# A selective scan on one core: the joint projection of a group issued in thirds over three pairs of states

## What was changed

The projection of a group becomes three items of TensorE's order, each a third of its products (for one run of positions: one of the three tiles of the sum): in pair 6 and pair 7 of the step, and in pair 0 of the next. It still takes one place in the order of banks, that of its first third, waits for its bank and its input once there, and signals after the last third. Of the two z products that stood behind it in pair 7 one stays, now between the second third and the last; the other goes to pair 1 of the next step, and the four that follow it go one pair back. The products, their operands and the other engines' programs stay the same.

```diff
--- before.py
+++ after.py
@@ -382,19 +382,25 @@
             if g is not None:
                 items[0].append(("dt", g, 2))
             zs = [("z", s_ + 2, q) for q in range(0 if g is not None else 2, ZQ)] if real(s_ + 2) else []
+            projected = due(s_ - 1, DBC_LEAD)
+            if projected is not None:
+                items[0].append(("dbc", projected, 2))
+                if real(s_ + 2):
+                    items[1].append(("z", s_ + 2, 1))
             for i, z in enumerate(zs):
-                items[min(i if len(zs) == 4 else (0, 1, 1, 2, 3, 4)[i], 7)].append(z)
+                items[min(i + (projected is not None) if len(zs) == 4 else (0, 1, 1, 2, 3, 4)[i], 7)].append(z)
             if (g := due(s_, DBC_LEAD)) is not None:
-                items[7].append(("dbc", g, 0))
+                items[6].append(("dbc", g, 0))
+                items[7].append(("dbc", g, 1))
             if (g := due(s_, BC_LEAD)) is not None:
                 items[7].append(("bc", g, 0))
             if (g := due(s_, DT_LEAD)) is not None:
                 items[7] += [("dt", g, 0), ("dt", g, 1)]
             elif real(s_ + 3):
-                items[7] += [("z", s_ + 3, 0), ("z", s_ + 3, 1)]
+                items[7] += [("z", s_ + 3, 0)] + ([("z", s_ + 3, 1)] if due(s_, DBC_LEAD) is None else [])
             return items
 
-        order = [it for s_ in range(FROM, UNTIL) for p in range(8) for it in bank_items(s_)[p]]
+        order = [it for s_ in range(FROM, UNTIL) for p in range(8) for it in bank_items(s_)[p] if it[0] != "dbc" or it[2] == 0]
         at = {it: i for i, it in enumerate(order)}
 
         def bank_free(pe, i):
@@ -466,8 +472,9 @@
         def _(pe):
             def fill(it):
                 kind, a, q = it
-                i = at[it]
-                bank_free(pe, i)
+                i = at[(kind, a, 0) if kind == "dbc" else it]
+                if kind != "dbc" or q == 0:
+                    bank_free(pe, i)
                 if kind == "z":
                     if q == 0:
                         pe.wait_ge(z_in[a % ZR], 96 * (a // ZR + 1))
@@ -482,14 +489,16 @@
                                                   start=True, stop=True)
                     mm.then_inc(z_mm, 1)
                 elif kind == "dbc":
-                    if a:
+                    if a and q == 0:
                         pe.wait_ge(xg_in, xg_loads[a])
-                    for r, (k, _, n, at_) in enumerate(runs_of[a]):
-                        src = xi_of(a, r)
-                        for u in range(TILES):
-                            mm = nc.tensor.matmul(ps_z[0:DBC, i % 2, at_:at_ + n], s.xp[:, k, u, :], src[:, u, :],
-                                                  start=(u == 0), stop=(u == TILES - 1))
-                    mm.then_inc(dbc_mm, 1)
+                    parts_of = [(r, u) for r in range(len(runs_of[a])) for u in range(TILES)]
+                    n_q = len(runs_of[a])
+                    for r, u in parts_of[q * n_q:(q + 1) * n_q]:
+                        k, _, n, at_ = runs_of[a][r]
+                        mm = nc.tensor.matmul(ps_z[0:DBC, i % 2, at_:at_ + n], s.xp[:, k, u, :], xi_of(a, r)[:, u, :],
+                                              start=(u == 0), stop=(u == TILES - 1))
+                    if q == 2:
+                        mm.then_inc(dbc_mm, 1)
                 elif kind == "dt":
                     pe.wait_ge(dbc_copied, a + 1)
                     for k, _, n, at_ in runs_of[a]:
```

## The computation

```python
B, DM, H, W = (2, 96, 48, 48); E = 192; R, N = (6, 16); L = H * W
xs = jnp.stack([xf, xf[..., ::-1], xt, xt[..., ::-1]], axis=1)        # (B, 4, E, L)
dbc = jnp.einsum('bkcl,krc->bkrl', xs, x_proj_w)                      # the joint projection
dlt, b, c = (dbc[:, :, :R], dbc[:, :, R:R + N], dbc[:, :, R + N:])
dlt = jnp.einsum('bkrl,kdr->bkdl', dlt, dt_proj_w) + dt_proj_b[None, :, :, None]
dlt = jax.nn.softplus(dlt)
dA = dlt[..., None] * A_log[None, :, :, None, :]
phi = jnp.exp(-jnp.cumsum(dA, axis=3))
dbx = dlt[..., None] * jnp.swapaxes(b, 2, 3)[:, :, None] * xs[..., None]
h = phi * jnp.cumsum(dbx / (phi + 1e-12), axis=3)
y = jnp.einsum('bkdln,bknl->bkdl', h, c) + Ds[None, :, :, None]
```

## Baseline

| | us |
|---|---|
| median of three runs | 2418.12 |
| the profiled execution's own time | 2416.6 |
| its span | 2414.8 |
| busy: TensorE / VectorE / ScalarE / GpSimd | 2084.5 / 1984.8 / 1771.5 / 1462.6 |
| granted TensorE clock, mean of the span | 0.935 |
| granted clock in 1044 to 1057, 1057 to 1070, 1070 to 1083 us | 1.00, 0.61, 1.00 |
| VectorE's L821 waiting for L517, in 400 to 1600 us | 72.2, in 59 waits |
| ScalarE's L617 waiting for L490, in the same stretch | 31.7, in 10 waits |
| VectorE's starts of two products each, at 1049.44, 1050.09, 1050.74 us | 0.65 apart |
| TensorE's starts: triangle 1048.80, z 1049.45, triangle 1049.67 | 0.65, then 0.22 |

### Profiler output for the unedited kernel

How to read it: one execution, slowest core, us unless ns; L and a number is a source line. 1 busy time by engine, 2 the same in 40 slices (tenths; PEclk the granted TensorE clock), 3 DMA queues, 4 the chain that set the end, 5 groups by cost and what they waited for, 6 DMA issues and landing times. The chain is left out here.

```text
span 2414.8 us, 31257 instructions
## 1 busy us (share of the span) xinstructions
PE 2084.5 (86%) x8844; PEld 1222.6 (51%) x8844; DVE 1984.8 (82%) x5148; ACT 1771.5 (73%) x2357; POOL 1462.6 (61%) x1340
## 2 busy tenths in 40 slices
PE   6578988889888889989888898888887896799996
PEld 3234544444444444445444444444444552499982
DVE  7379999998998999999999989999995497633337
ACT  2288898888988988888888889889992553433346
POOL 3566986876877868879878778788776000300001
PEclk9779999999999989999999999999999997799997
DMA  2331221221211212212212112112112100103011
GB/s 70 130 72 38 47 59 22 61 57 24 59 46 38 62 34 49 58 36 49 58 23 63 48 30 62 45 38 52 27 31 54 30 1 0 39 1 81 1 46 34
DMA packets 221584, 107.16 MB, mean 44 GB/s; under 512 B 187733, under 2 KB 217485, under 8 KB 219978
## 3 DMA queue, kind: packets, MB, share of 16 engines
q1 hardware_dynamic: 221138, 104.52, 17.6%
q0 software_dynamic: 112, 0.53, 0.1%
q10 hardware_dynamic: 168, 0.12, 0.0%
HBM read 74.90 MB, written 30.21 MB: 44 GB/s over the span
## 5 line engine op out<-in xcount | busy, mean ns | idle before, releaser
L517 PE MATMUL n_ps_s<-s_u,s_tri 128*128 128x384 f32 (+1 forms) x2240 | 989.1, 530 | 139.7 <-DVE s_u L821 138.1
L821 DVE SCALAR_TENSOR_TENSOR s_u<-s_phi,n_bc,n_ps_s 128x192 f32<-128x192 f32 x2336 | 849.4, 403 | 92.8 <-PE n_ps_s L517 92.8
L811 DVE SCALAR_TENSOR_TENSOR s_u<-s_u,n_bc,n_ps_x 127x192 f32<-127x192 f32 x2336 | 850.0, 403 | 6.3 <-ACT s_u L605 5.0
L713 POOL TENSOR_TENSOR n_half<-s_u 127x384 f32<-127x384 f32 x584 | 581.9, 1002 | 259.2 <-DVE s_u L821 245.1
L588 ACT ACTIVATE s_phi<-n_ps_z 128x512 f32<-128x512 f32 x876 | 502.1, 586 | 72.4 <-PE n_ps_z L480 71.2
L517 PEld LDWEIGHTS n_ps_s<-s_u,s_tri 128*128 128x128 f32 (+1 forms) x2240 | 357.1, 197 | 375.1 <-issue 203.9
L600 ACT ACTIVATE s_u<-s_phi,s_eps 127x1024 f32<-127x1024 f32 x438 | 503.2, 1149 | 24.5 <-DVE s_u L811 10.6
L605 ACT ACTIVATE s_u<-s_u 127x1024 f32<-127x1024 f32 x438 | 459.7, 1050 | 4.6
L480 PE MATMUL n_ps_z<-n_ad,n_z 96*128 96x256 bf16 (+3 forms) x1848 | 357.4, 289 | 44.9 <-ACT s_phi L588 28.3
L480 PEld LDWEIGHTS n_ps_z<-n_ad,n_z 96*128 96x128 bf16 (+3 forms) x1848 | 166.6, 102 | 394.5 <-issue 159.3
L717 POOL TENSOR_TENSOR n_half<-n_half 127x384 f32<-127x384 f32 x292 | 316.5, 1084 | 22.9
(11 more groups left out here) (209 smaller groups left out, 2383.7 us busy)
## 6 DMA issues: line engine op xcount, KB each, us to landing
n_z<-zc_scratch SPq DMA_DIRECT2D x876, 47.6 KB, 2.5
zc_scratch<-n_parts SPq DMA_DIRECT2D x54, 381.0 KB, 3.1
n_xg<-xi_scratch SPq DMA_DIRECT2D x14, 762.0 KB, 4.5
s_tw<-in_tw SPq DMA_DIRECT2D x8, 648.0 KB, 4.7
xi_scratch<-s_phi SPq DMA_DIRECT2D x3, 1152.0 KB, 4.2
xi_scratch<-s_u SPq DMA_DIRECT2D x3, 1152.0 KB, 8.2
p_ti<-in_ti SPq DMA_DIRECT2D x8, 432.0 KB, 3.8
s_low<-in_x SPq DMA_DIRECT2D x2, 864.0 KB, 8.8
```

The lines of the kernel that those rows point to most:

```text
L517: nc.tensor.matmul(ps_s[0:ROWS + 1, i % 3, 0:2 * E], tri[0:n, :], xs[0:n, j % B, p * 2 * E:(p + 1) * 2 * E], start=True, stop=True).then_i ...
L713: p_.tensor_tensor(half[:, min(i, 1), :], x[:, 0:2 * E], x[:, 2 * E:4 * E], ALU.add).then_inc(halved, 1)
L811: ins = v_.scalar_tensor_tensor(by_gd(xs[0:ROWS, j % B, n * E:(n + 1) * E]), by_state(gs[0:ROWS, j % 2, :], n), scalar(j, ROWS, 0, n), by_ ...
L821: ins = v_.scalar_tensor_tensor(by_gd(xs[0:ROWS + 1, j % B, n * E:(n + 1) * E]), by_state(phi[0:ROWS + 1, j % PR, :], n), scalar(j, ROWS + ...
```

## A guess before measuring

VectorE was taken to bound the scan. Losing its first wait alone would win 21.6 us (2396.5 us), but ScalarE's chain gives that back and starts about 0.2 us later in 17 groups, about 3.5 us more: 2421 us, range 2402 to 2432.

## Measured

The edit cost 0.61% of the run time.

The change takes 2431.72 us (median of four runs, 2430.39 to 2433.19) against 2417.36 us for the kernel before beside it. The ratio is 1.0061, 95% interval 1.0043 to 1.0078: 14.4 us or 0.6% slower. The prediction was 2421 us, a loss of about 3.5 us.

A forecast was written before the change was run, and what follows sets the result against it.

The forecast's parts named there:

- forecast loss of about 3.5 us: 17 groups in which ScalarE's chain starts about 0.2 us later, because the projection's last third ends later: 2421 us.
- VectorE's wait of 1.27 us behind the projection goes: Triangles run two pairs ahead and cover a lateness of 0.9 us; alone 21.6 us over 17 groups, 2396.5 us.
- The 21.6 us that this alone would win are given back: Behind dt's third product VectorE's wait ends by ScalarE's chain, started at the projection's copy, so VectorE's earlier arrival wins nothing.
- A single wait growing from 2.54 to 3.8 us: Behind dt's third product, VectorE arrives 1.27 us sooner and waits about 3.8 us for its triangle.
- The first third starts one pair, 1.3 us, earlier, so the last ends 0.2 us later: On TensorE, two triangles and a state product (0.65 + 0.65 + 0.22 us) stand ahead of the last third.
- z's second product, moved behind a triangle, is still in time: On TensorE, z's second product, now behind the copy and a triangle, still reaches ScalarE in time; no cost.
- The lower clock around dt's products stays: TensorE's lower clock around dt's products should stay as it is; no size given.
- The other side: ScalarE's chain has slack in most groups, or clock recovers sooner: about 2400 us; faster by over 0.2% had 0.27.
- The chance of 0.38 for slower: Whole kernel slower by over 0.2%: chance 0.38, beside 0.35 for within 0.2% and 0.27 for faster.

## Review

### Why the prediction was wrong: the last third ended 0.87 us later, not 0.2

The measured outcome is 14.4 us slower (2431.72 against 2417.36 us), four times the forecast loss of about 3.5 us. The change issues the joint projection of a group in three parts, in pairs 6 and 7 of a step and pair 0 of the next, where it stood whole in pair 7. The main cause: the last third of it ends later, and with it starts a run of ScalarE's work (copy, a step's exponentials and logs, dt's softplus) that has no slack. In the group looked at (the one of about 1050 us), ScalarE idles 4.15 us ahead of the copy where it idled 3.28: 0.87 us more. From the start of the triangle ahead of the projection (pair 6) to the end of that run of work the traces show 0.86 to 0.90 us more in each of the 17 groups, 14.8 us together. That the run has no slack is shown: one more exponential of 0.48 us in it, with TensorE's order untouched, made the kernel 0.37% slower (1.0025 to 1.005), 8.9 us, where 17 x 0.48 are 8.2. With the cut kept but the last two thirds together in pair 7 the projection ended where it had, and the loss was gone (2416.03 against 2418.37 us, ratio 0.999).

Point by point:

- *VectorE's wait of 1.27 us behind the projection goes.* Right: it is 0.15 us after. But it is of no account: with z's second product put back directly behind the last third it was 0.84 us, and the time was the same (2431.76 us).
- *The 21.6 us that this alone would win are given back, because VectorE's later wait, behind dt's third product, ends by ScalarE.* Right in the mechanism, and this kept the prediction from 2396.5 us. The place was only half right. A single wait growing from 2.54 to 3.8 us was forecast; it stayed at 2.54, and a new one of 1.84 us stands ahead of it, where VectorE needs the last gain (ScalarE's exponential that ends a step's work) of the next step. The sign was in the trace of before: VectorE's first product of that step started at 1057.28, right behind the gain's end at 1057.20 and 0.04 us later than its own pace, so it had no time in hand there either.
- *The first third starts one pair, 1.3 us, earlier, so the last ends 0.2 us later.* Wrong, and the step that failed. VectorE's pace of 1.3 us a pair was taken for TensorE's at that place. In pair 5 of the same step TensorE sums the states, 1.8 us, and runs behind: pair 6's triangle started only 0.65 us ahead of pair 7's. Two triangles and a z product, 0.65 + 0.65 + 0.22 = 1.52 us, were put ahead of the last third for a head start of 0.65 us: 0.87 us later. The term of the sum was about 0.2 us and measured 0.87; 17 of them are 14.8 us instead of the 3.5 predicted, which with the rest of the forecast kept gives about 2432 us.
- *z's second product, moved behind a triangle, is still in time.* It was, but by luck: only because the copy had become late by more than was forecast. On the kernel before, the same move of z alone made it 2429.36 against 2418.37 us, 0.5% slower (1.0035 to 1.0065): ScalarE stood 0.66 us for that product. In the change it hides behind the copy, whose bank it needs: with z's second product put back directly behind the last third the time stayed at 2431.76 us, and with z's first exponential taken ahead of the copy it was 2433.09. The parts do not add up; the later one counts. A slip of only 0.2 us may therefore have cost more than 3.5 us too, up to 11 us if this product had come as late there (an estimate, 17 x 0.66; not run).
- *The lower clock around dt's products stays.* In the mean it does: the granted clock is 0.934 against 0.935. In the group looked at it was 0.50 (1.2 of 2.4 GHz) from 1059.25 to 1067.80 us before and from 1069.44 to 1074.50 us after, both times behind dt's first two products and a triangle; after the change TensorE had also stood idle for 1.85 us. The second stretch is shorter, but dt's third product took 2.06 us and VectorE's wait behind it 2.54 us in both.
- *The other side: ScalarE has slack or the clock recovers sooner, most of the first wait is kept, 2400 us.* The run with one more exponential shows no slack on ScalarE, and the time did not come down. The chance of 0.38 for slower was too low for a mechanism whose main part was read rightly.

The change did remove VectorE's bubble of 1.27 us, but the projection was completed 0.87 us later, and its reader needed the whole. The Trainium skill, "Perfetto Trace Analysis", section "Optimizing Scalar/DVE Operations", has it that when ScalarE or VectorE is not saturated but causes bubbles on other engines, breaking up its instructions may let work be completed sooner; what was cut here was TensorE's work, and it was not completed sooner.

The table load that ends ScalarE's run takes 1.28 us ahead of softplus and 1.28 us behind it. The Trainium skill, "ScalarE: Activation LUTs", section "What ACT_TABLE_LOAD costs", gives about 1283 ns for a table load, and this trace agrees. The same section adds about 1380 ns of drain to every switch; here softplus starts 1.29 us behind the start of the load (1067.41 to 1068.70 us), so nothing of that size shows in the chain.

What stays open: the whole projection one pair earlier won 10.2 us by the ratio (6.5 to 13.8), while its chain ended sooner by 0.27 to 0.65 us in the 17 groups, 6.9 us together. The two kernels' profiled executions differ by 6.1 us (2410.53 and 2416.6), so the traces show no more than that; what the other 3 us are, or whether they are chance, is not shown. How long dt's third product takes does not settle it: it varies from group to group in each trace with the place at which the clock falls, and in the group looked at it took 1.11 instead of 2.06 us both here and with z's second product back in pair 0, where nothing was won.

### What to carry to other kernels

When the burst of an accumulating product is spread, its end moves by what is put ahead of the last piece, less the head start of the first: count both, and ask who waits for the whole. Take the head start from the engine's own rows at that place, not from the pace of the engine that bounds the kernel on average, because an item such as the state sum just ahead may have used up the lead. And where an engine that is busy 73% of the span works without a gap through one stretch, look for who starts right behind its last instruction: there a delay of 0.5 us is paid in full. In such a place the way to gain is to start the run sooner: the whole projection, uncut and one pair earlier, made this kernel 0.42% faster (2409.26 against 2418.37 us).

### What the runs showed of the hardware

Nothing on the chip itself was surprising. Cutting an accumulation of six recorded products into two stretches with a triangle into another tensor of PSUM between them cost nothing that can be measured (ratio 0.999, 0.998 to 1.0). The projection took 2.55 us from first start to next in one piece (1044.31 to 1046.86 us), and 0.85 us for each third with triangles between them (1052.99 to 1053.84 us). The granted clock fell behind dt's products at a different place of the same order from group to group: in the trace of the kernel before, dt's third product took 1.11 us in the group of about 305 us (at a granted clock of 1.00, 2.4 GHz) and 2.06 us in that of about 1059 us (at 0.50, 1.2 GHz). What that does to the median was not measured.
